# A linear-attention stage rewritten ahead of a six-layer window-attention stage: combined gate matrix, head sums on TensorE, four scan buffers, no barrier

## What was changed

The gate's two matrices are multiplied on the chip once (`gk`), the bias enters by a one-row product, and ScalarE reads the gate's input from PSUM. Small loads are joined and the constants are split in two loads. Sets of functions are loaded in ScalarE by hand, one for both exp and log. The scan has four buffers for keys times values and four for the products with the queries; of the latter the first 64 columns are left out, which no output reads. GpSimd adds the first three pairs; TensorE gathers the pairs and the last two into PSUM, transposing as it adds. gamma, beta and silu are joined ahead; beta enters by a product of its own. Transposes that only kept TensorE busy become products of zeros. The block's end between the stages is taken out. In stage two the loops of PE, POOL, ACT and DVE are cut at another place; those of PE and POOL are shown. Not shown: the same cut in ACT's loop (with `exp_table` ahead of the exponentials and `gelu_table` ahead of the gates, where the automatic loads were) and in DVE's (maximum and differences of a tile go to the start of the next iteration, with steps 0 to 2 of the inverse norm one place later), `values` and `mix_heads` split in two parts, and the buffers' declarations. Order of the groups in the diff: constants, loads, POOL, PE, ACT, DVE.

```diff
--- before.py
+++ after.py
-WARM_START = 13
+WARM_START = 15
 ROW_HALVES = ((0, 0), (64, 1))
 SPAN = 512
 PREFIX = LENGTH - SPAN
+LOW = 64
+READ = SPAN - LOW
+PAIRED, NSQ, NKV = 3, 4, 4
...
-P1_PACK = [("wv", DIM), ("wk", DIM), ("wg", DIM), ("wout", DIM), ("wgk1", RANK), ("bgk", 1), ("gam", 1), ("bet", 1)]
+P1_PACK = [("wv", DIM), ("wk", DIM), ("wg", DIM), ("wout", DIM), ("wgk1t", DIM), ("wgk2", DIM), ("bgk", DIM), ("gam", 1),
+           ("bet", 1)]
...
-        with nc.Block() as block:
...
+                def load_x(part):
+                    s = slice(part * NPRE, (part + 1) * NPRE)
+                    sp.dma_start(x_tok[:, s, :], xr[:, s, :]).then_inc(x_loaded[part], 16)
+                load_x(0)
+                sp.dma_start(const_sb[:, 0:P], consts[:, 0:P]).then_inc(ident_loaded, 16)
+                load_x(1)
+                sp.dma_start(p1_sb[:, :], p1w).then_inc(p1_loaded, 16)
+                sp.dma_start(const_sb[:, P:c_n], consts[:, P:c_n]).then_inc(const_loaded, 16)
+                sp.dma_start(wkr[:, :, :], wk_rep).then_inc(krep_loaded, 16)
+                sp.dma_start(wqr[:, :, :], wq_rep).then_inc(qrep_loaded, 16)
+                sp.dma_start(rope_sb[:, :, :, :, :].rearrange("p t n c e -> p t (n c e)"), rope).then_inc(tab_loaded, 16)
+                sp.dma_start(scales[:, :, :, :, :].rearrange("p l n c e -> p (l n c e)"),
+                             turn_scales.rearrange("(o a) -> o a", o=1).to_broadcast([P, DEPTH * 4 * DH])
+                             ).then_inc(tab_loaded, 16)
...
+                for pair in range(PAIRED):
+                    pool.wait_ge(read_done, 2 * pair + 2)
+                    a, b = 2 * pair % NSQ, (2 * pair + 1) % NSQ
+                    nc.gpsimd.tensor_tensor(sq[:, a, :], sq[:, a, :], sq[:, b, :], ALU.add).then_inc(paired, 1)
...
+                pool.wait_ge(tab_loaded, 32)
                 def turn_table(t):
...
                 for s in range(NT + 3):
                     t0, t1, t2, t3 = (tile(s - back) for back in range(4))
                     if t2:
+                        normalise(t2, 0, 0)
                         normalise(t2, 1, 0)
                         normalise(t2, 0, 1)
                         normalise(t2, 1, 1)
-                    if t1:
-                        add_turned(t1, 0, 0)
-                        add_turned(t1, 0, 1)
-                        add_turned(t1, 1, 0)
                     if t0:
                         turn_table(t0)
                     if t3:
+                        edge(t3)
+                    if t1:
+                        add_turned(t1, 0, 0)
+                        add_turned(t1, 0, 1)
+                    if t3:
                         inverse_deviation(t3)
+                    if t1:
+                        add_turned(t1, 1, 0)
                     if t2:
                         probabilities(t2)
                     if t1:
                         add_turned(t1, 1, 1)
-                    if t2:
-                        edge(t2)
-                    if t1:
-                        normalise(t1, 0, 0)
...
+                def keep_busy(b, n):
+                    for _ in range(n):
+                        nc.tensor.matmul(bank(b)[:, 3 * P:4 * P], idle[:, :], idle[:, :], start=True, stop=True)
+                pe.wait_ge(const_ready, 3)
+                keep_busy(7, WARM_START)
+                pe.wait_ge(ident_loaded, 16)
+                for part in range(2):
+                    for i in range(NPRE):
+                        pe.wait_ge(normed1, part * NPRE + i + 1)
+                        last = turn(bank(part)[:, i * P:(i + 1) * P], xn1[:, part * NPRE + i, :])
+                        if i < NPRE - 1:
+                            keep_busy(7, 1)
+                    last.then_inc(turned1, 1)
+                    if part == 0:
+                        pe.wait_ge(p1_loaded, 16)
+                        pe.wait_ge(const_ready, 4)
+                        nc.tensor.matmul(bank(2)[:, 0:P], wgk1t, wgk2, start=True, stop=True).then_inc(gk_done, 1)
+                        nc.tensor.matmul(bank(4), ones_row[:, 0:P], bgk_row.unsqueeze(1).to_broadcast([1, NPRE, DIM]),
+                                         start=True, stop=False, skip_group_check=True)
+                        nc.tensor.matmul(bank(5), bgk_row, ones_row[:, :], start=True, stop=False, skip_group_check=True)
+                        pe.wait_ge(turned1_out, 1)
+                        pe.wait_ge(gk_out, 1)
+                        for i in range(NPRE):
+                            last = nc.tensor.matmul(bank(4)[:, i * P:(i + 1) * P], xnT1[:, i * P:(i + 1) * P], gk[:, :],
+                                                    start=False, stop=(i == NPRE - 1), skip_group_check=True)
+                        last.then_inc(z_done, 1)
+                window = xnT1[:, PREFIX:LENGTH]
+                pe.wait_ge(turned1_out, 2)
+                nc.tensor.matmul(bank(5), gk[:, :], window, start=False, stop=True, skip_group_check=True).then_inc(z_done, 1)
+                nc.tensor.matmul(bank(0), wv1, window, start=True, stop=True).then_inc(vT_done, 1)
+                def keys_values(i):
+                    last = nc.tensor.matmul(bank(6 + i // 2)[:, (i % 2) * 2 * P:(i % 2 + 1) * 2 * P],
+                                            xnT1[:, i * P:(i + 1) * P], wvk1, start=True, stop=True)
+                    if i % 2 == 1:
+                        last.then_inc(vk_done, 1)
+                for i in range(NPRE):
+                    keys_values(i)
+                pe.wait_ge(const_loaded, 16)
+                pe.wait_ge(log_ready, 1)
+                for i in range(NPRE):
+                    for j in range(i, NPRE):
+                        last = nc.tensor.matmul(bank(1)[:, i * P:(i + 1) * P], later if j == i else ones,
+                                                zb[:, j * P:(j + 1) * P], start=(j == i), stop=(j == NPRE - 1))
+                last.then_inc(suffix_done, 1)
+                def key_rows(kk):
+                    if kk == 0:
+                        pe.wait_ge(krep_loaded, 16)
+                        pe.wait_ge(log_ready, 2)
+                    wait(pe, krep_used, kk - 1)
+                    nc.tensor.matmul(bank(4 + kk % 2), wkr[:, kk, :], window, start=True, stop=True).then_inc(krep_done, 1)
+                def query_rows(kk):
+                    if kk == 0:
+                        pe.wait_ge(qrep_loaded, 16)
+                    wait(pe, read_done, kk - 1)
+                    nc.tensor.matmul(bank(6 + kk % 2)[:, 0:READ], wqr[:, kk, :], window[:, SPAN - READ:SPAN],
+                                     start=True, stop=True).then_inc(qrep_done, 1)
+                def gather(b, first, last_one):
+                    for i in range(NWIN):
+                        rows = slice(LOW, P) if i == 0 else slice(0, P)
+                        cols = slice(i * P - LOW + rows.start, (i + 1) * P - LOW)
+                        at = dict(tile_position=(0, LOW)) if i == 0 else {}
+                        done = nc.tensor.matmul(bank(i)[rows, 0:P], sq[:, b, cols], ident, start=first and i > 0,
+                                                stop=last_one, skip_group_check=True, **at)
+                        if last_one:
+                            done.then_inc(o1_done, 1)
+                    if not last_one:
+                        done.then_inc(gathered, 1)
+                key_rows(0)
+                key_rows(1)
+                pe.wait_ge(k_pre_out, 2)
+                pe.wait_ge(vdec_ready, 1)
+                for i in range(NPRE):
+                    last = nc.tensor.matmul(bank(2)[:, 0:P], vdec[:, i, :], k_pre[:, i, :],
+                                            start=(i == 0), stop=(i == NPRE - 1))
+                last.then_inc(state_done, 1)
+                query_rows(0)
+                query_rows(1)
+                nc.tensor.matmul(bank(3), wg1, window, start=True, stop=True).then_inc(g1_done, 1)
+                pe.wait_ge(vT_out, 1)
+                nc.tensor.matmul(bank(0)[:, 0:P], idle[:, :], idle[:, :], start=True, stop=False, skip_group_check=True)
+                for kk in range(2, GLA_DH):
+                    key_rows(kk)
+                    query_rows(kk)
+                    if kk == 3:
+                        pe.wait_ge(decay_ready, 1)
+                        pe.wait_ge(state_masked, 1)
+                        pe.wait_ge(silu_ready, 1)
+                    if kk % 2 == 1:
+                        pair = kk // 2 - 1
+                        pe.wait_ge(paired, pair + 1)
+                        gather(2 * pair % NSQ, pair == 0, False)
+                for kk in range(2 * PAIRED, GLA_DH):
+                    pe.wait_ge(read_done, kk + 1)
+                    gather(kk % NSQ, False, kk == GLA_DH - 1)
+                pe.wait_ge(gates_ready, 2)
+                order = [(0, 0)] + [at for i in range(1, NWIN) for at in ((0, i), (1, i - 1))] + [(1, NWIN - 1)]
```

(212 more changed lines are left out.)

513 lines of the change are left out of this document (129 added, 384 removed).

## The program it belongs to

```python
# x: (2, 1024, 128)
def gla(x):                      # 16 heads of 8
    q, k, v = heads(x @ Wq), heads(x @ Wk), heads(x @ Wv)
    gk = heads(log_sigmoid(x @ Wgk1 @ Wgk2 + bgk2) / 16)      # Wgk1 128x16, Wgk2 16x128
    for t in range(L):
        state = state * exp(gk[t])[..., None] + v[t][..., None] * k[t][..., None, :]
        out[t] = einsum('bhvk,bhk->bhv', state, q[t])
    out = layernorm(out) * gamma + beta
    return (out * silu(x @ Wg)) @ Wout

def window_net(x):
    for i in range(6):           # 16 heads of 64, window 32
        x = local_attention(shift(x), Wqkv[i], q_scale[i], k_scale[i], Wo[i]) + x
        x = (a * gelu(g)) @ W2[i] + b2[i] + x       # a, g = split(layernorm(shift(x)) @ W1[i] + b1[i])
    return x

x = x + layernorm(gla(layernorm(x)))
x = x + layernorm(window_net(layernorm(x)))
```

## Baseline

| | |
|---|---|
| median of 3 runs | 485.06 us (483.62 to 492.68) |
| the profiled execution | 484.25 us, span 482.5 us (core 1, slowest) |
| spans of the 8 cores | 469.8 to 482.5 us |
| PE / PEld busy | 391.6 us (81%) / 276.1 us |
| DVE, ACT, POOL busy | 347.6, 266.4, 267.4 us |
| stretch 12 to 33 us | PE clock 0.66, DVE busy 4.03 us |
| stretch 33 to 56 us | PE clock 0.98, DVE busy 19.96 of 23 us |
| stretch 56 to 78 us | PE clock 0.84, DVE busy 10.09 of 22 us |
| stretch 96 to 460 us | PE busy 308.6 of 364 us, clock 0.99 |

### Profiler output for the unedited kernel

One profiled execution on the slowest core, in us unless ns is written; L12 is line 12 of the kernel. 1 busy time (PEld: TensorE's weight loads), 2 busy tenths in 40 slices (PEclk: granted clock), 3 DMA queues, 4 the chain that ended last, 5 costly groups with the idle time before them and its releaser, 6 DMA issues.

```text
span 482.5 us, 15995 instructions; the slowest of 8 cores (469.8 to 482.5 us)
## 1 busy us (share of the span) xinstructions
PE 391.6 (81%) x6507; PEld 276.1 (57%) x6507; DVE 347.6 (72%) x827; ACT 266.4 (55%) x485; POOL 267.4 (55%) x338
## 2 busy tenths in 40 slices
PE   5978758869789889799888898987987788898653
PEld 5443555445566666566666565755655555666542
DVE  4129765959698797877978978777786867977523
ACT  1170013534576766757767677475674756767630
POOL 4005755854657558476575584754747465574400
PEclk9589998879999999999999999998999999999995
DMA  6991000110101134033140240421404031010000
GB/s 146 307 284 40 0 1 1 46 46 1 46 1 46 35 102 130 4 91 86 49 132 26 67 129 8 132 63 29 130 5 133 10 81 47 2 46 14 25 2 16
DMA packets 17749, 30.89 MB, mean 64 GB/s; under 512 B 1566, under 2 KB 11308, under 8 KB 17676
## 3 DMA queue, kind: packets, MB, share of 16 engines
q1 hardware_dynamic: 17676, 29.87, 21.5%
HBM read 19.83 MB, written 0.20 MB: 42 GB/s over the span
## 4 chain that ended last, share of the span: by engine, by line
PE 22%; issue 19%; DVE 19%; POOL 11%; ACT 11%; POOLq 0%; DVEq 0%
PE PS L916 7%; POOL kq L745 7%; PE PS L816 5%; DVE kq_sin L1133 4%; ACT L1059 4%; DVE kq L1133 4%; PE PS L885 3%; PE PS L947 3%; DVE u L1223 3%; ACT ge L1059 3%; DVE ss L1151 2%; DVE ex L1200 2%; DVE mx L1194 2%; ACT ex L1053 1%; PE PS L809 1%
## 5 line engine op out<-in xcount | busy, mean ns | idle before, releaser
L745 POOL TENSOR_TENSOR kq<-kq,kq_sin 128x512 f32<-128x512 f32 x76 | 103.3, 1381 | 10.4 <-DVE kq_sin L1133 9.5
L752 POOL TENSOR_TENSOR kq<-kq,inv 128x512 f32<-128x512 f32 x76 | 76.8, 1042 | 25.6 <-DVE inv L1181 25.6
L1133 DVE TENSOR_TENSOR kq<-PS,turn_tab 128x512 f32<-128x512 f32 x76 | 51.8, 682 | 45.7 <-PE PS L816 45.7
L816 PE MATMUL PS<-wkq,XS 128*128 128x512 f32 x152 | 76.3, 627 | 4.7 <-issue 2.4
L1012 ACT ACTIVATE sqr<-PS 128x512 f32<-128x512 f32 x76 | 45.4, 597 | 33.0 <-DVE kq_sin L1133 33.0
L776 POOL TENSOR_TENSOR pn<-ex,er 128x512 f32<-128x512 f32 x19 | 19.8, 1042 | 73.6 <-DVE er L1210 73.6
L1133 DVE TENSOR_TENSOR kq_sin<-PS,turn_tab 128x512 f32<-128x512 f32 x76 | 51.6, 679 | 0.0
L809 PEld LDWEIGHTS PS<-const_sb,kq 128*128 128x128 f32 x304 | 36.0, 141 | 19.9 <-issue 18.2
L1151 DVE TENSOR_REDUCE ss<-sqr 128x16 f32<-128x1024 f32 x38 | 45.7, 1206 | 0.3 <-ACT sqr L1012 0.2
L809 PE MATMUL PS<-const_sb,kq 128*128 128x128 f32 x304 | 42.7, 273 | 0.4 <-POOL kq L752 0.3
L816 PEld LDWEIGHTS PS<-wkq,XS 128*128 128x128 f32 x152 | 27.1, 198 | 27.0 <-issue 25.6
(11 more groups left out here) (142 smaller groups left out, 767.0 us busy)
## 6 DMA issues: line engine op xcount, KB each, us to landing
vs<-vn SPq DMA_DIRECT2D x19, 384.0 KB, 4.1
wkq<-in_Wqkv SPq DMA_DIRECT2D x12, 512.0 KB, 7.0
w_v<-in_Wqkv SPq DMA_DIRECT2D x6, 512.0 KB, 7.0
w_o<-in_Wo SPq DMA_DIRECT2D x6, 512.0 KB, 8.0
vs<-vn SPq DMA_DIRECT2D x18, 128.0 KB, 4.6
w<-in_W SPq DMA_DIRECT2D x6, 341.0 KB, 5.7
scales<-in_turn_scales SPq DMA_DIRECT2D x1, 768.0 KB, 11.1
w<-in_W SPq DMA_DIRECT2D x6, 128.0 KB
```

What stands on the lines that cost most here:

```text
L745: nc.gpsimd.tensor_tensor(part, part, head_half(kq_sin, n, j), ALU.add).then_inc((k_sum, q_sum)[n], 1)
L752: nc.gpsimd.tensor_tensor(part, part, by.unsqueeze(2).to_broadcast([P, 8, DH]), ALU.mult).then_inc((k_hat, q_hat)[n], 1)
L816: return nc.tensor.matmul(bank(b), XS[:, t.col:t.col + P], w, start=True, stop=True)
L1133: return nc.vector.tensor_tensor(dst.rearrange("p h (c e) -> p h c e", c=2), src if c == 0 else src[:, :, ::-1, :], tab.unsqueeze(1).to_br ...
```

## Expected

Bound by a serial first stage of about 77 us and 19 second-stage tiles paced by TensorE and its hand-overs: 485 - 12 + 4 - 0.6 - 1.8 - 2 - 2 is about 470.5; allowing 1 for stage two, 469.5 us, range 460 to 477.

## On the chip

New time over old: 1.0342, so slower.

The change made the kernel slower: 504.72 us median (499.22 to 509.12, 4 runs) against 484.72 us (483.62 to 492.68, 4 runs), a ratio of 1.0342 with a 95% interval of 1.0251 to 1.0433. The forecast was 469.5 us, range 460 to 477. The time of a run is that of its slowest core and moves by several per cent with the clock that single cores are granted, on the chip of the experiments above all (the kernel before took 503.06 and 509.47 us there); traces are therefore read by the median of their eight cores.

The account below looks back on a forecast made before the run.

Parts of the forecast that it names:

- The scans: First stage's scan loop: TensorE's waits and gathers at keys 4 and 6 cost 4 us, four buffers buy about 0.6 us.
- the prediction's own sum: Scans, keys 4 and 6: 1.9 us addition, 1 gather, 0.6 matmul against a scan's 1.3; about 2.2 us each.
- The front: Before the first scan: bias wait, products, copies and table loads go; first scan at about 25.5 us, 12 us less.
- The tail and the missing block end: After the scans: last addition and wait 1.8 us less, ScalarE's scaling some 2 us, stage two's earlier start 2 us.
- Stage two: The 19 tiles: mostly the same order cut elsewhere; counted as nothing, plus or minus 4 us, then 1 us allowed.
- The other side: Stage two's new order costs 1 us on each of 19 tiles, giving about 488 us; chance of slower 0.02.

## Afterwards

### Why the prediction was wrong

The main cause of the slowdown is TensorE's order in the scan loop. In the median core the stretch of the scans went from 18.6 to 31.4 us, of a span that grew by 15.9 us from 479.6 to 495.5; with nothing changed but TensorE's order there (gathers behind later key and query rows, key rows one key ahead) the scans took 19.3 us and the median span was 479.0 us.

- **The scans: right in kind, far too small.** The prediction saw that TensorE would wait for GpSimd's pair sum and gather it ahead of the key rows that VectorE wants, and put 2.2 us on each of two places, 4 us less 0.6 in all. Measured, the two iterations took 7.1 and 7.0 us against 2.37, 9.4 us together. In the terms of the prediction's own sum (addition, gather, one key's rows, less a scan) it was 2.03 + 2.24 + 1.53 - 1.27 us, 4.5 in place of 2.2: the steps that failed are the prices of the gather and of the rows, put at 1 and 0.6 us. The granted clock was at its lower level (0.50) over that gather, after TensorE had been busy for 1.0 of the 2.3 us before it; at a clock of 1.00 the same gather took 1.30 us, and a key's rows took 1.02. A second coupling was overlooked, which acts without any gather: VectorE now asks for the rows of key kk+2 within iteration kk, but on TensorE they stand behind the query rows of key kk+1, which need the product that closes iteration kk-1. That idled VectorE for 0.78 us in each other iteration, 3.19 us in place of 2.37, 2.5 us in three of them. The first interval took 3.79 us in place of 2.38, as the gate's product stands ahead of key 2's rows; that was overlooked too, and the last interval gave back 0.5 us. With only the gathers moved the scans took 7.7 us less, with the key rows one key ahead as well 4.4 us less again. The Trainium skill, "TensorE: Matmul & The Clock Gate", section "The mechanism", says that matmuls start and end in program order. The trace agrees: key rows whose inputs were there ran at 46.02 us, behind the gather that began at 43.99 us.
- **The front: 12 us forecast, 2.7 us measured.** The forecast chained the durations of the work and put the new order of the loads at nothing; that step failed. The identity's load was put ahead of the second half of x, whose statistics started at 8.6 us in place of 5.4. VectorE takes both statistics before it normalises, so TensorE idled, 3.84 us in one core, where the granted clock was 0.54 from 8 to 26 us and the one-row product of the bias took 1.91 us in place of 1.01. In the median of the cores the clock there was 0.72, and 0.67 before the change. With both halves of x loaded first, in one execution, it was 0.95 and the first scan started at 25.1 us; the forecast had said 25.5. The other part is that the forecast took its start, 37.42 us, from the slowest core; the median of the kernel before is 34.3 us.
- **The tail and the missing block end: about 4 us plus 1.8 us forecast, 0.4 us measured** from the last product to stage two. With the scans at 19.3 us, by TensorE's order there alone, it was 19.9 us against 23.0, so some 3 us of the 5.8 were there. They went with the clock: in the changed kernel seven cores took 22.6 to 22.7 us at a granted clock of 0.74 and the eighth 20.4 us at 0.83; with the scans at 19.3 us all eight took 19.8 to 19.9 us at 0.91.
- **Stage two: "nothing, plus or minus 4 us" forecast, 5.3 us lost.** With the four loops put back in their former order it took 404.2 us against 408.9, and 403.6 us before the change. A tile in the steady part takes 19.4 us in both; against the former order the loss lies in the first eight tiles (136.8 and 132.8 us), at a median clock of 0.90 against 0.95 from 100 to 200 us. The kernel before took only 128.6 us for these tiles, and for the rest of stage two 4 us more than with the former order put back. Over all of stage two the clock was 0.95 with the new order, also where TensorE's order in the scans was mended (408.4 us), and 0.96 to 0.97 with the former. Whether the lower clock makes the tiles longer or longer waits lower the clock is open. Transposes in the norms' gaps in place of products of zeros did not bring it back in sum (411.4 us).
- **The other side.** The prediction's strongest way to a slower kernel was 1 us on each tile, about 488 us. Its cause was real at about a quarter of that size; the slowdown came by the scans, whose loss the prediction had named and counted at about a quarter. The chance of 0.02 for slower was far too low for a term that hung on a chain across three engines.

With both orders mended the median core took 473.9 us, 5.7 us under the kernel before, with the late load of x still in it.

### What to carry to other kernels

Buffers do not decouple engines whose instruction order still ties them: when one engine is made to ask for its input one step earlier, walk the producer's order and see what stands ahead of that input and which result of the consumer it waits for. Work that only collects results belongs behind whatever the pacing engine asks for next. Count a wait of TensorE twice, once as itself and once in the products after it at the lower clock; and judge a start-up chain by the landing of its first input before its arithmetic.

### What the runs showed of the hardware

- A 64 KB load between the two halves of x (256 KB each) moved the second half's use by some 3 us, from 5.4 to 8.6 us in the median core; with it behind them it was 5.7 us. The Trainium skill, "DMA: Bandwidth & Descriptors", section "Bandwidth", gives 0.95 us for a 64 KB transfer measured alone, on another issuing path. The trace has more than that: with the load moved behind both halves, the second half was used 2.9 us earlier.
- One late input costs more than its own delay: with x used 2.9 us later the first scan came 6.5 us later. The clock went with it: from 8 to 26 us the median core was granted 0.72 in place of 0.95, and one core 0.54 in place of 1.00. Over the eight cores of the changed kernel the first scan came at 26.6 us where that clock was 0.91, at 29.6 to 31.9 where it was 0.72 and at 34.7 and 34.9 where it was 0.54 and 0.55.
- Two instruction orders with the same products were granted different clocks over the same stretch, 0.90 and 0.95 in the median of the cores from 100 to 200 us, and stage two differed by 4.7 us. What in the order does it, and whether the clock is cause or effect, stays open.
